# TensorE's array used as two halves of 64 rows in an attention and gated-FFN block

## The edit

Every product of 128 rows in the up and down projections becomes two matmuls of 64 rows, one in each half of the array, that write two different banks at the same time; over two phases (straight and crossed) each bank gets both halves of its rows. In the scores each half of the array holds one head (48 rows for the maxima, 50 for the exponentials), and a step fills a pair of banks; a copy of the keys goes to the upper half by DMA. The ring is now two pairs. The LoRA product of the up projections is no longer added to the weights but is one more pair of matmuls per bank pair, on x times A, which the key and value projection now computes as well. The weights of the down projection are merged two tiles at a time. The output of `pv` is turned on DVE with its transpose instead of on TensorE. The softmax slots have 13 groups of the FFN in place of 10 and reach into the down projection; both output projections come at the end.

```diff
-PER_SLOT = 10
...
+PER_SLOT = 13
+MAX_AT, MROW_AT, PV_AT, TURN_AT, EXP_AT = (0, 3, 5), 11, 9, 9, (9, 11, 12)
...
     def down(half):
...
-            yield ahead
-            for kk, d in order:
-                yield [("ffn2", half, kk, d)]
+        straight, crossed = [(0, False), (1, False)], [(0, True), (1, True)]
+        groups = []
+        if half == 0:
+            for pair, cross in straight + crossed:
+                groups += [[("ffn2", 0, 0, pair, cross)], [("ffn2", 0, 1, pair, cross)]]
+            groups[0] += [("ba", 2), ("gsplit", 0, 2)]
+            groups[3] += [("gsplit", 0, 3)]
+        for k in range(2 if half == 0 else 0, HT):
+            first, second = (straight, crossed) if k % 2 == (1 - half) else (crossed, straight)
+            for n, (pair, cross) in enumerate(first + second):
+                group = [("ffn2", half, k, pair, cross)]
+                ahead = half * HT + k + 2
+                if n == 0 and ahead < 2 * HT:
+                    group.append(("gsplit", ahead // HT, ahead % HT))
+                if n == 1 and half == 0 and k % 2 == 0 and k // 2 + 2 <= HT // 2:
+                    group.append(("ba", k // 2 + 2))
+                if half == 0 and k == HT - 1 and n >= 2:
+                    group += [("gate", 0, 2 * pair), ("gate", 0, 2 * pair + 1)]
+                groups.append(group)
...
+        return groups
     def output(half):
-        out = [("gate", half, d) for d in range(DT)]
+        out = []
         for d in range(DT):
...
-                steps += {0: [("max", a, 0)], 1: [("max", a, 1)], 2: [("max", a, 2)],
-                          3: [("max", a, 3)], 4: [("max", a, 4)], 5: [("max", a, 5)],
-                          8: [("mrow", a)]}.get(k, [])
-            if 0 <= c < UNITS:
-                steps += {2: [("pv", c)], 6: [("olt", c)], 9: [("ot", c)]}.get(k, [])
+                steps += [("max", a, n) for n in range(3) if MAX_AT[n] == k]
+                steps += [("mrow", a)] if MROW_AT == k else []
+            if 0 <= c < UNITS and k == PV_AT:
+                steps += [("pv", c)]
+            if 0 <= c < UNITS and k == TURN_AT:
+                steps += [("turn", c)]
+            if k == PV_AT:
+                if s == 2:
+                    steps += [("vt", 1)]
+                if s % 4 == 2 and s // 2 + 2 < Q_TILES + 1:
+                    steps += [("q", s // 2 + 1), ("q", s // 2 + 2)]
             if 0 <= b < UNITS:
-                steps += {2: [("exp", b, 0)], 3: [("exp", b, 1)], 4: [("exp", b, 2)],
-                          5: [("exp", b, 3)], 6: [("exp", b, 4)], 7: [("exp", b, 5)]}.get(k, [])
...
+            if s % 2 == 0 and 2 <= s // 2 + 1 < Q_TILES and k == 12:
+                steps += [("qmove", s // 2 + 1)]
+    rest = main[at:]
...
+def place(steps):
+    at, holder, banks, before = 0, {}, {}, {}
+    for step in steps:
+        if step[0] in SINGLE_BANK:
+            n = 1
+        elif step[0] in BANK_PAIR:
+            n = 2
+            at += at % 2
+        else:
+            continue
+        at %= AUX_RING
+        banks[step] = at
+        before[step] = [holder[b] for b in range(at, at + n) if b in holder]
+        for b in range(at, at + n):
+            holder[b] = step
+        at = (at + n) % AUX_RING
+    return banks, before
...
+            def spread_keys(half):
+                cols = slice(half * HALF, (half + 1) * HALF)
+                sp.wait_ge(k_ready, half + 1)
+                sp.dma_start(kst[UPPER:UPPER + EXP_ROWS, cols].bitcast(F32), kst[0:EXP_ROWS, cols].bitcast(F32)
+                             ).then_inc(k_moved[half], 16)
+                sp.wait_ge(u_hi, half + 1)
+                for blk, part in ((0, 0), (1, 0), (2, 1)):
+                    if part == 1:
+                        sp.wait_ge(u_lo, half + 1)
+                    for w in range(2):
+                        r0 = w * UPPER + blk * RANK
+                        sp.dma_start(ust[r0:r0 + RANK, cols].bitcast(F32),
+                                     u_part(part)[w * RANK:(w + 1) * RANK]).then_inc(u_moved[half], 16)
...
             def ba(step):
...
+                kk = step[1]
+                take_bank(step)
+                pe.wait_ge(lora_lo, lora2_low("lora2", 3))
+                pe.wait_ge(lora_lo, lora2_low("lora2", merged_tiles(kk)[-1] // 4))
+                for e, k in enumerate(merged_tiles(kk)):
+                    rows = LORA_HALVES[e]
+                    mm = pe.matmul(aux(step, e), lora2_t[rows, k * P:(k + 1) * P], lora2_t[rows, HT * P:HT * P + DIM],
+                                   start=True, stop=True)
                 mm.then_inc(aux_filled, 1)
...
             def ffn1(step):
                 _, t, i = step
-                half, w, c = i // 8, (i // 4) % 2, i % 4
...
+                    pe.wait_ge(w_lo, low_no[("w", "w13", 2 * t + 1)] + 1)
+                if c == 0 and straight:
+                    pe.wait_ge(up_done, up_no[t, half])
+                if c == 0 and not straight:
+                    if t == 0:
+                        pe.wait_ge(xlo_ready, 4 * (half + 1))
+                    else:
+                        pe.wait_ge(gate_done, 2 * (t - 1) + half + 1)
+                which = (0, 1) if straight else (1, 0)
+                for w_part, m_part in ((0, 0), (0, 1), (1, 0)):
+                    for rows, w in zip(ROWS, which):
+                        mm = pe.matmul(bank[2 * half + w][:, :], w13[rows, t % 2, w, w_part, c * P:(c + 1) * P],
+                                       x_parts(c, half)[m_part][rows],
+                                       start=not straight and (c, w_part, m_part) == (0, 0, 0), stop=False)
+                if straight and c == DT - 1:
+                    if t == 0:
+                        pe.wait_ge(u_moved[half], 16 * U_DMAS)
+                    part = [t in range(*p) for p in LORA_TILES].index(True)
+                    pe.wait_ge(lora_lo, 2 * part + 2)
+                    for rows, w in zip(LORA_HALVES, which):
+                        mm = pe.matmul(bank[2 * half + w][:, :], lora_b[rows, t, :],
+                                       ust[rows, half * HALF:(half + 1) * HALF], start=False, stop=True)
                 if c == DT - 1:
-                    mm.then_inc(h_ready, 1)
+                    mm.then_inc(up_done, 1)
...
                 half, o, b2 = unit(u)
                 kcol = (2 * half + b2) * SEQ
                 st = stack[(u // 2) % 2]
-                ps = take_bank(step)
+                take_bank(step)
                 if k == 0:
                     pe.wait_ge(q_moved[(u // 2) % 2], 16 * Q_DMAS * (u // 4 + 1))
-                    pe.wait_ge(k_ready, half + 1)
-                if k < 4:
-                    mm = pe.matmul(ps[:, :], st[0:96, k, b2 * SEQ + P:b2 * SEQ + 2 * P],
-                                   kst[0:96, :, kcol:kcol + SEQ], start=True, stop=True)
+                    pe.wait_ge(k_moved[half], 16)
+                if k < 2:
+                    for n in range(2):
+                        for e in range(2):
+                            rows = slice(e * UPPER, e * UPPER + QK_ROWS)
+                            mm = pe.matmul(aux(step, e)[:, n * SEQ:(n + 1) * SEQ],
+                                           st[rows, 2 * k + n, b2 * SEQ + P:b2 * SEQ + 2 * P],
+                                           kst[rows, kcol:kcol + SEQ], start=True, stop=True)
                 else:
-                    for n in range(2):
-                        mm = pe.matmul(ps[:, 256 * n:256 * n + 256],
-                                       st[0:96, 2 * (k - 4) + n, b2 * SEQ:b2 * SEQ + P],
...
             def shifted_scores(step):
...
-                    mm = pe.matmul(ps[:, :], kst[0:KROWS, e, kcol:kcol + P],
-                                   st[0:KROWS, 2 * pp:2 * pp + 2, b2 * SEQ:(b2 + 1) * SEQ],
-                                   start=True, stop=True)
+                for e in range(2):
+                    rows = slice(e * UPPER, e * UPPER + EXP_ROWS)
+                    if k == 0:
+                        mm = pe.matmul(aux(step, e), kst[rows, kcol + P:kcol + 2 * P],
+                                       st[rows, :, b2 * SEQ + P:b2 * SEQ + 2 * P], start=True, stop=True)
+                    else:
+                        mm = pe.matmul(aux(step, e), kst[rows, kcol:kcol + P],
+                                       st[rows, 2 * k - 2:2 * k, b2 * SEQ:(b2 + 1) * SEQ], start=True, stop=True)
                 mm.then_inc(aux_filled, 1)
...
-            def olt(step):
...
             def ffn2(step):
...
-                mm = three_passes(bank[d][:, :], w, [g_entry(half, k, part) for part in (0, 1)],
...
+                        pe.wait_ge(gate_done, 2 * HT - 1 + pair)
+                    else:
+                        pe.wait_ge(f_read, 2 * pair + 2)
+                pe.wait_ge(g_lo, half * HT + k + 1)
+                if half == 0:
+                    pe.wait_ge(w_lo, low_no[("w2", k)] + 1)
+                if held[pair] != crossed:
```

(192 more changed lines are left out.)

628 lines of the change are left out of this document (258 added, 370 removed).

## The computation

```python
# x: (4, 256, 512) float32; 32 heads of 16, with one key head and one value head for all
def attn(x, wq, wk, wv, wo):
    q = (x @ wq).reshape(B, T, 32, 16); k = x @ wk; v = x @ wv
    scores = einsum('bqhd,bkd->bhqk', q, k) * 0.25          # causal mask
    probs = softmax(scores, axis=-1)
    return einsum('bhqk,bkd->bqhd', probs, v).reshape(B, T, C) @ wo

def lora_linear(x, w, a, b):                                # rank 16
    return x @ w.T + ((x @ a.T) @ b.T) * 2.0

def ffn(x):                                                 # hidden size 1376
    g = silu(lora_linear(x, w1, A1, B1)) * lora_linear(x, w3, A3, B3)
    return lora_linear(g, w2, A2, B2)

xn = layernorm(x)
return x + attn(xn) * silu(ffn(xn))
```

## The kernel as it stood

| | us |
|---|---|
| median of 3 runs (lowest to highest) | 361.16 (360.55 to 361.79) |
| time of the profiled execution | 359.03 |
| span in its trace | 357.3 |
| TensorE busy (share of the span) | 342.9 (96%) |
| weight loads | 258.6 (72%) |
| DVE busy | 234.5 (66%) |
| ACT busy | 152.3 (43%) |
| POOL busy | 118.2 (33%) |

### Profiler output for the unedited kernel

One profiled execution on the slowest core, in us unless ns is written; L12 is line 12 of the kernel. 1 busy time (PEld: TensorE's weight loads), 2 busy tenths in 40 slices (PEclk: granted clock), 3 DMA queues, 4 the chain that ended last, 5 costly groups with the idle time before them and its releaser, 6 DMA issues.

```text
span 357.3 us, 5314 instructions
## 1 busy us (share of the span) xinstructions
PE 342.9 (96%) x1731; PEld 258.6 (72%) x1731; DVE 234.5 (66%) x779; ACT 152.3 (43%) x281; POOL 118.2 (33%) x114
## 2 busy tenths in 40 slices
PE   7799998999999999999999999999999997999996
PEld 2577885877777777786687787686567885888885
DVE  7987979667747848757658675767456683452144
ACT  3456243634545426434344354474563383033020
POOL 1644322422422404213142142253842486051000
PEclk9899999999999999999999999999999998999999
DMA  7844132132122113104003113112322322150002
GB/s 272 319 117 104 47 77 75 39 84 61 59 70 54 61 39 81 34 24 99 30 31 91 32 39 80 51 40 72 111 66 56 90 73 74 61 176 0 0 14 105
DMA packets 16139, 26.85 MB, mean 75 GB/s; under 512 B 3024, under 2 KB 4160, under 8 KB 16112
## 3 DMA queue, kind: packets, MB, share of 16 engines
q1 hardware_dynamic: 16112, 26.52, 25.3%
HBM read 17.85 MB, written 2.10 MB: 56 GB/s over the span
## 4 chain that ended last, share of the span: by engine, by line
PE 81%; DVE 9%; issue 4%; POOL 3%; ACT 2%; SPq 0%; DMA 0%; ACTq 0%; DVEq 0%
PE bank L525 18%; PE bank L526 18%; PE bank L527 18%; PE bank L670 4%; PE bank L622 4%; PE bank L656 4%; PE bank L652 3%; PE bank L626 2%; PE bank L682 2%; PE bank L674 2%; POOL stack L1095 2%; POOL qsplit L1115 2%; PE bank L549 2%; PE bank L578 1%; DVE weff L969 1%
## 5 line engine op out<-in xcount | busy, mean ns | idle before, releaser
L1004 DVE CUSTOM_DVE_ANT_0 bank<-bank,mask_sel 128x256 f32<-128x256 f32 (+1 forms) x256 | 84.8, 387 | 24.8 <-PE bank L622 20.6
L525 PE MATMUL bank<-xsplit,w 128*128 128x512 f32 (+1 forms) x176 | 72.2, 410 | 0.0
L526 PE MATMUL bank<-xsplit,w 128*128 128x512 f32 (+1 forms) x176 | 69.4, 394 | 0.0
L527 PE MATMUL bank<-xsplit,w 128*128 128x512 f32 (+1 forms) x176 | 69.3, 394 | 0.0
L830 ACT ACTIVATE p<-bank 128x512 f32<-128x512 f32 x96 | 56.5, 598 | 25.4 <-PE bank L656 20.9
L1109 POOL TENSOR_SCALAR_AFFINE_SELECT p<-p 128x512 f32<-128x512 f32 (+1 forms) x48 | 37.5, 787 | 60.7 <-ACT p L830 60.6
L1095 POOL TENSOR_TENSOR w<-weff,w 128x512 fp32r<-128x512 f32 x22 | 28.3, 1290 | 80.1 <-ACT w L758 80.1
L1035 DVE TENSOR_TENSOR w<-g,w 128x512 fp32r<-128x512 f32 (+1 forms) x22 | 25.4, 1174 | 24.9 <-ACT w L856 24.9
L527 PEld LDWEIGHTS bank<-xsplit,w 128*128 128x128 f32 (+1 forms) x176 | 32.7, 186 | 8.3
L526 PEld LDWEIGHTS bank<-xsplit,w 128*128 128x128 f32 (+1 forms) x176 | 33.1, 188 | 6.6
L1004 DVE DVE_READ_ACCUMULATOR2_ANT rowmax<- 128x1 f32 x256 | 36.2, 142 | 0.0
(11 more groups left out here) (106 smaller groups left out, 620.6 us busy)
## 6 DMA issues: line engine op xcount, KB each, us to landing
stack<-qsplit SPq DMA_DIRECT2D x96, 64.0 KB, 2.0
raw<-in_w13T SPq DMA_DIRECT2D x22, 256.0 KB, 2.7
raw<-in_w2T SPq DMA_DIRECT2D x10, 256.0 KB, 2.7
g<-in_x SPq DMA_DIRECT2D x8, 256.0 KB, 5.0
raw<-in_xT SPq DMA_DIRECT2D x8, 256.0 KB, 2.7
outT<-p SPq DMA_DIRECT2D x7, 256.0 KB, 3.8
raw<-in_wq SPq DMA_DIRECT2D x4, 256.0 KB, 2.6
stack<-mrow SPq DMA_DIRECT2D x64, 4.0 KB
```

The source lines that it names most:

```text
L525: pe.matmul(out, w_parts[0], m_parts[0], start=start, stop=False)
L526: pe.matmul(out, w_parts[0], m_parts[1], start=False, stop=False)
L527: return pe.matmul(out, w_parts[1], m_parts[0], start=False, stop=stop)
L1004: last = nc.vector.tensor_tensor_reduce(out=scores, in0=scores, in1=m, scale=1.0, scalar=-3.0e38, op0=ALU.add, op1=ALU.max, accum_out=out)
```

## Expected

TensorE was taken to bound the kernel. Per unit 0.65 + 0.7 + 0.9 = 2.25 us saved, times 16 is 36 us, with some 6 us given back: 361 - 36 + 6 = 331 us, between 313 and 358.

## Timing with the edit

Run time went down by 7.0%.

| | before | after |
|---|---|---|
| median, us | 360.86 (357.16 to 361.79, 4 runs) | 334.95 (333.58 to 336.19, 4 runs) |
| ratio to before, 95% interval | 1 | 0.930 (0.922 to 0.938) |
| span of the trace, us | 357.3 | 332.7 |
| TensorE busy, us | 342.9 | 314.3 |
| TensorE matmul instructions | 1731 | 2587 |

A forecast was written before the change was run, and what follows sets the result against it.

The forecast's parts named there:

- TensorE bounds the kernel before and after: Whole kernel: between 120 and 160 us TensorE has work for all 40.00 us, DVE for 27.50, so array passes count.
- The projections gain nothing by themselves: Up and down projections: each full matmul becomes two of 64 rows side by side, one passage of 512 columns as before.
- The strongest counter-case: About 840 pairs of matmuls: if they start 0.28 us apart, 42 us come back, 373 us; chance of slower 0.14.
- the eight matmuls of the product with v: Evidence from `pv` that array parts run together: 1.06 us in all, where starts 0.23 us apart would need 1.87.
- The scores save 0.7 us per unit in the maxima and as much in the exponentials: Attention, per unit: maxima fall from 1.40 us to about 0.75, exponentials from 1.38 to 0.69.
- The turning saves 14.4 us: Output of `pv`: transposes leave TensorE, 9.6 us for `olt` over 16 units, about half for `ot`; 0.9 us per unit.
- 6 us given back by mode changes, loads and waits: Half/full array changes around `pv` and `q`, two weight loads per passage, waits in two bank pairs: some 6 us lost.
- feared at nearly 80% in the slots: DVE keeps sixteen reductions per unit, gets two transposes: near 80% busy in the shorter slots, so maxima may arrive late.

## Looking back

### Why the prediction was right

The main cause of the 26 us is that the row maxima and exponentials pass through the array half as often, two heads side by side, while the projections around them work in the same halves, so that little is paid for changing the mode. From start to start they cost 49.5 us before and 28.8 after, which is 20.7 of the 24.6 us by which the two traces differ; the transposes of the output, taken off TensorE, are another 8.4, and 4.5 are given back elsewhere. With the full array put back in projections, scores and transposed maxima, and all else kept, the kernel took 368.05 us in place of 334.95.

- **TensorE bounds the kernel before and after: right in the main.** It holds 83% of the chain of waits afterwards, and in the stretch from 120 to 160 us it has work for all 40.00 us. From 200 to 240 us it has 36.76 only, and part of the time waits for DVE.
- **The projections gain nothing by themselves: right.** A pair of 64-row matmuls is 0.23 us from the next, as a full matmul was; the up projections with their LoRA work went from 134.2 to 132.0 us. The strongest counter-case, pairs spaced at 0.28 us by their two weight loads, did not come: 2587 loads instead of 1731 fit beneath the matmuls. The Trainium skill, "TensorE: Matmul & The Clock Gate", The mechanism (Part 3), says that matmuls addressed to different tiles of the array overlap; this trace agrees, at 0.23 us a pair. The forecast had taken it from the eight matmuls of the product with v, 1.06 us in all, and set 1.87 us against them; eight times 0.23 is 1.84, and to the end of the last one, as the 1.06 is counted, it would be 2.01. The reading stands.
- **The scores save 0.7 us per unit in the maxima and as much in the exponentials, 21.6 us over 16 units: right.** From start to start they went from 49.5 to 28.8 us, 20.7 us less: 9.1 in the maxima, 11.6 in the exponentials.
- **The turning saves 14.4 us: mis-sized, the step that failed.** It was priced by the sum of busy times, 9.6 us and half as much again, but consecutive matmuls overlap: from start to start both rounds were 8.4 us. And done alone, in the kernel before, turning on DVE gained 2.3 us only (358.61 against 360.91), since DVE then kept TensorE waiting for maxima and bank space. In the changed kernel it is worth more than either figure: with the transposes put back on TensorE there, the kernel took 365.51 us, 31 us more. Whole-array transposes then stand among half-array matmuls, 62 more changes of mode, some 12 us by estimate; beside the 8.4 us of the transposes the rest are waits.
- **6 us given back by mode changes, loads and waits: near in size, and that in part by luck.** 20.7 and 8.4 less 24.6 measured in the trace leave 4.5. The loads took nothing and the mode changes little: the kernel before already had starts 0.32 us apart going into the product with v (202.45 to 202.77 us), and of the steps beside it only the queries grew, by 1.6 us. The waits were real. DVE, feared at nearly 80% in the slots, has 27.28 of 40 us between 120 and 160, but 34.82 of 40 (87%) between 200 and 240, where the slots reach into the down projection, and TensorE waited 4.0 us for DVE's merging of its weights. In sums from start to start the down projection with its merging grew by 3.9 us and the transposed maxima by 2.2 (the wait behind the last of them), against 3.9 saved in the up and output projections, which the forecast had at nothing.

The longest of these waits, in the timeline of the changed kernel (start us, us, engine, line, and in brackets idle before and its releaser):

```profile
250.38 0.53 PE L690 MATMUL bank_pair<-ident_r,msplit 64*128 64x64 f32 x4
250.77 1.17 DVE L1073 TENSOR_TENSOR w<-g,w 128x512 fp32r<-128x512 f32 x1
251.86 0.68 DVE L1004 SCALAR_TENSOR_TENSOR weff<-bank_pair,raw 128x512 f32<-128x512 f32 x1
...
252.69 0.50 PE L709 MATMUL bank_pair<-stack,kst 50*128 50x512 f32 x2 [1.77 <-DVE weff L1004]
```

and its granted clock just behind it (fields after the stretch: PE, PEld, DVE, ACT, POOL busy, clock, DMA):

```profile
254.00:256.00 2.00, 2.00 (x15) 1.94 (x13) 0.17 (x1) 2.00 (x4) 1.79 (x3) 0.52 0.25 85
256.00:258.00 2.00, 2.00 (x14) 1.95 (x12) 2.00 (x9) 0.30 (x1) 0.00 (x0) 0.63 0.00 0
```

The exponentials need the bank pair that the merged weights of the down projection still fill; DVE empties it only behind a subtraction of 1.17 us, and TensorE idles 1.77 us. One to three microseconds later the granted clock is at 0.52, the 1.2 GHz level, and nine pairs take 2.99 us (255.51 to 258.50) in place of 2.07. That the idle time brought the clock down is read from their order only; no run here took it away, and a wait of 1.44 us before 225.84 us was followed by no such fall (granted clock 1.00 from 200 to 240 us).

So the sum was 36 less 6 us, and the trace shows 29.1 less 4.5. The turning was 6.0 us too high and the scores 0.9; what is given back was 1.5 too high as well, so that 331 lies closer to 334.95 than the turning alone would have put it.

Why the projections had to be halved although they gain nothing: with the scores alone in halves the kernel took 375.28 us in its one run, no less than with the whole array everywhere (368.05), and with the projections alone in halves 393.85, where both in halves take 334.95. The two mixed kernels are together 66 us above the other two and change the mode of the array 334 times more: 0.17 to 0.20 us each, the lower figure without a DMA wait and a lower granted clock that fell into them. The Trainium skill, "TensorEngine Tiling (Array Packing)", Key Properties, says that changing the tiling mode, not just the tile, drains the engine; the traces agree, with 0.3 us and more between starts at such a border instead of 0.23.

### What to carry to other kernels

A matmul with 64 rows or fewer can share the array with another at no cost in time, but only where its neighbours work in the same mode: count the borders between modes, at 0.2 us each here, before halving a step, and halve the neighbours too, even if they gain nothing. Price matmuls by the distance between starts and never by their busy time. When work goes to another engine, price what is taken off the array and then ask who will wait for the longer list of that engine.

### What the runs showed of the hardware

- Going over between half and whole array costs some 0.1 us on either side of the border, 0.2 us in all: with the projections whole and the scores in halves, a pair of exponentials and three whole matmuls took 1.33 us to the next starts where without borders they take 0.94, and the two mixed kernels against the two others give 0.17 to 0.20 us (66 us over 334 changes). The prediction allowed for such changes, but not for their deciding whether halving pays.
- Two weight loads and two matmuls of 64 rows by 512 columns fit in 0.23 us, the time of one load and one matmul of 128 rows.
- Very short pairs gain as well: eight matmuls of 128 columns in halves took 0.40 us (155.30 to 155.70), and 6.6 us in all where the whole array needed 13.7.
- DVE's transpose took 0.71 us for 128x512 from a bank and 0.45 us for 128x256, as in these groups of the changed kernel:

```profile
L1062 DVE STREAM_TRANSPOSE turned<-bank_pair 128x512 f32<-128x512 f32 x16 | 11.4, 714 | 14.8 <-PE bank_pair L726 14.7
...
L1069 DVE STREAM_TRANSPOSE oT<-on 128x256 f32<-128x256 f32 x16 | 7.1, 445 | 0.6
```
